# Refined attention of layer 1 as one interleaved stream: score, hidden and refine steps in one order, block-diagonal queries, score copies onto 16 partitions

## The chip, the cores and the metric

One core of a Trainium2 chip runs the whole program, two transformer blocks, in one launch. The metric is the device time of one execution in microseconds. All tensors are float32.

## The reference, cut to what matters

The program runs two blocks; each is a modulated layer norm, an attention, a residual, a layer norm, a mixture of experts, a residual. The change concerns the attention of the second block alone ("refined attention"). With batch 2, N = 1024 positions, 16 heads of 64:

```python
scores = jnp.einsum('bhid,bhjd->bhij', q, k) * scale          # q, k after rope
kerple = -p * jnp.log1p(a * dist[None])                       # a bias by |i - j|, per head
combined = jnp.concatenate([attn_t, kerple_t], axis=-1)       # 32 values per (i, j): 16 heads, twice
hdn = jax.nn.gelu(jnp.dot(combined, w1) + b1, approximate=False)
refined = jnp.dot(hdn, w2) + b2                               # 16 values per (i, j)
scores = scores + kerple[None] + refined
scores = jnp.where(causal[None, None], scores, -jnp.inf)
weights = jax.nn.softmax(scores, axis=-1)
out = jnp.einsum('bhij,bhjd->bhid', weights, v)               # then heads joined, times w_o
```

So between the scores and the softmax stands a small two-layer network over the 16 heads of each (query, key) pair, with 32 hidden values.

## The kernel before, in words

`refined_attention` (line 1182) runs once for each of the two batch entries b. Its queries are cut into 8 tiles of 128; the tiles are taken in the order 3, 4, 2, 5, 1, 6, 0, 7 (`TILES`), and tile T works on `length` = 128 (T + 1) keys, so 512, 640, 384, 768, 256, 896, 128, 1024. Each engine (TensorE, written PE; VectorE, DVE; ScalarE, ACT; GpSimd, POOL; and SyncE, SP, which issues the DMAs) has an order of its own, written out by loops in its block; the engines meet only at semaphores. `BANK` is 512 columns, one PSUM bank; the PSUM tile `ps` has eight.

For each tile:

1. **Scores** (PE `scores`, L1286): for each head one product of 64 rows with `qs` (queries of this tile) and `kT`, two where `length` is over 512. Even heads are moved out of PSUM by ACT (L1370), odd ones by DVE (L1434), into one of six slots of `work`; SP then copies each head by one DMA (L1267) into the arena `rows` so that the 16 heads of a query lie on neighbouring partitions: partitions h, h+16, ..., eight of them. The queries of the next tile are loaded after the last score (L1258).
2. **Hidden** (PE `hidden`, L1295): all DMAs of the tile must have landed. A unit is one group g of 8 queries (16 groups in a tile) and up to 512 keys. Two products of 128 rows with `kron1[0]` and `kron1[1]`, in each of which half of the rows are zero, give the hidden values; DVE adds the bias table (L1444) and writes `work`, ACT applies Gelu (L1376). PSUM holds two such pairs (`hp`, banks 0 to 3).
3. **Refine** (L1304), four units later (`LAG = 4`): two products with `kron2`, each of 64 output partitions; POOL has meanwhile added the bias to the raw scores (L1422), DVE adds the two and takes the row maxima (L1451).
4. **Softmax**: after a batch of groups ACT computes their exponentials (L1381), with a switch of its function table before (to the exponential) and after (back to Gelu). For each group DVE inverts the sum (L1473) and scales the row (L1475). PE transposes it in blocks of 128 (L1314), ACT writes it back (L1388).
5. **Values** (L1325), output heads moved by ACT and DVE (L1414, L1513), output projection (L1333), residual.

The scores of tile k+1 are computed after nearly all transposes of tile k; hidden units of k+1 begin after values of k. Before it, `project_qkv` makes q, k, v for this b; for b = 1 it first loads `w_qkv` again, into the arena.

Of the kernel before, what the change touches and what calls it, by code (L numbers as in the profile page):

```python
# [252 lines left out]
def project_qkv(core, layer, b, xT, w_qkv, qT, kT, V, ident, extra, q_dram=None,  # L253
# [15 lines left out]
    with ExitStack() as c:  # L269
# [79 lines left out]
        def _(act):  # L349
# [16 lines left out]
            def move_T(t, j):  # L366
                act.wait_ge(T_made[j], t + 1)
                z = Z[:, :].rearrange("p (a q) -> p a q", q=P)
                half = z.shape[1] // 2
                for s in range(2):  # L370
                    nc.scalar.activation(dst[j][:, half * s:half * s + half, bass.ts(t, P)], z[:, half * s:half * s + half, :],
                                         ACT.Copy).then_inc(T_out[j], 1)
# [25 lines left out]
        def _(dve):  # L398
# [54 lines left out]
            if layer == 1:  # L453
                i = TILES[0]
                dve.wait_ge(qT_out, 2 * i + 2)
                nc.vector.tensor_copy(qs[:, :, :], qT[:, :, i * P:(i + 1) * P]).then_inc(q_copied, 1)
# [643 lines left out]
ORIGIN = N - P + P // 2 + NG  # L1100
# [84 lines left out]
def refined_attention(core, b, X, arena, kT, V, w_out, ident, gate, qs, q_stored, q_dram, kron1, kron2, hid_tab, score_tab):  # L1185

# [3 lines left out]
    SLOTS = 6  # L1194
    LAG = 4
    f_in = core.signals("f_in0 f_in1 f_in2 f_in3 f_in4 f_in5")
    (q_in, s_made, s_out_act, s_out_dve, h_made, hid_made, gelu_made, r_made, kerple_added, f_made, max_step,
     max_made, p_made, inverted, p_normed, z_made, z_out, pv_made, oT_out, y_made, x_step, x_done) = core.signals(
        "q_in s_made s_out_act s_out_dve h_made hid_made gelu_made r_made kerple_added f_made max_step "
# [4 lines left out]

    units = [(k, g, at, min(BANK, length[k] - at)) for k in range(NT) for g in range(NG) for at in range(0, length[k], BANK)]
    first_unit = [next(n for n, u in enumerate(units) if u[0] == k) for k in range(NT)] + [len(units)]


    per_batch = [NG // 4 if length[k] > BANK else NG // 2 if length[k] > BANK - P else NG for k in range(NT)]
    batch_units = [per_batch[k] * -(-length[k] // BANK) for k in range(NT)]  # L1210

    z_lag = [batch_units[k] + LAG + 2 for k in range(NT)]
    last_batch = [first_unit[k + 1] - batch_units[k] for k in range(NT)]
    with ExitStack() as c:
        work = core.sbuf(c, "work", [P, SLOTS, N])
        oT = core.sbuf(c, "oT", [P, NP, P])
        mx = core.sbuf(c, "mx", [P, 2, NG])
        nmax = core.sbuf(c, "nmax", [P, NG])
        esum = core.sbuf(c, "esum", [P, NG])
# [10 lines left out]
        row = lambda k, g: rows[:, g, base[k]:base[k] + length[k]]  # L1230
        hs = lambda n: work[:, n % SLOTS, :]
        hp = lambda n, a: bank(2 * (n % 2) + a)
        rp = lambda n: bank(4 + n % 2)
        O = lambda half: bank(4 + half)
        zp = lambda n: bank(6 + n % 2)
        y = bank(6)

        def batch_done(k, n):

            m = n - first_unit[k] + 1  # L1240
            if m <= 0 or m % batch_units[k]:
                return []
            q = m // batch_units[k]
            return list(range((q - 1) * per_batch[k], q * per_batch[k]))

        def rows_wait(eng, n):

            if n >= SLOTS:
                eng.wait_ge(f_in[n % SLOTS], 16 * (n // SLOTS))

        @block.sync
        def _(sp):
            sp.wait_ge(q_stored, 16 * NT * (b + 1))
            for k in range(NT):
                i = TILES[k]
                if k:
                    sp.wait_ge(s_made, H * k)
                    sp.dma_start(qs[:, :, :], q_dram[:, :, i * P:(i + 1) * P]).then_inc(q_in, 16)  # L1258
                if k >= 2:
                    sp.wait_ge(pv_made, k - 1)  # L1260
                for h in range(H):
                    n = H * k + h
                    if h % 2 == 0:
                        sp.wait_ge(s_out_act, n // 2 + 1)
                    else:
                        sp.wait_ge(s_out_dve, n // 2 + 1)
                    sp.dma_start(rows[h:h + P - H + 1:H, :, base[k]:base[k] + length[k]],  # L1267
                                 work[:, n % SLOTS, 0:length[k]]).then_inc(f_in[n % SLOTS], 16)

        @block.tensor  # L1270
        def _(pe):
            def scores(k):
                if k:
                    pe.wait_ge(q_in, 16 * k)
                    pe.wait_ge(hid_made, 2 * first_unit[k])
                for h in range(H):
                    n = H * k + h
                    if h >= 2:
                        if h % 2 == 0:
                            pe.wait_ge(s_out_act, n // 2)  # L1280
                        else:
                            pe.wait_ge(s_out_dve, n // 2)
                    r = slice(DH * (h % 2), DH * (h % 2) + DH)
                    for at in range(0, length[k], BANK):
                        w = min(BANK, length[k] - at)
                        last = nc.tensor.matmul(bank(2 * (h % 2) + at // BANK)[:, 0:w], qs[r, h // 2, :],  # L1286
                                                kT[r, h // 2, at:at + w], start=True, stop=True)
                    last.then_inc(s_made, 1)

            def hidden(n):  # L1290
                w = units[n][3]
                if n >= 2:
                    pe.wait_ge(hid_made, 2 * (n - 1))
                for a in range(QA):
                    last = nc.tensor.matmul(hp(n, a)[:, 0:w], kron1[a][:, :], F(n), start=True, stop=True)  # L1295
                last.then_inc(h_made, 1)

            def refine(n):
                w = units[n][3]
                pe.wait_ge(gelu_made, n + 1)  # L1300
                if n >= 2:
                    pe.wait_ge(f_made, n - 1)
                for a in range(QA):
                    last = nc.tensor.matmul(rp(n)[64 * a:64 * a + 64, 0:w], kron2[:, 0:64], hs(n)[:, a * BANK:a * BANK + w],  # L1304
                                            start=True, stop=True)
                last.then_inc(r_made, 1)

            def transpose(n):
                k, g, at, w = units[n]
                pe.wait_ge(p_normed, NG * k + g + 1)  # L1310
                if n >= 2:
                    pe.wait_ge(z_out, n - 1)
                for c in range(0, w, P):
                    last = nc.tensor.transpose(zp(n)[:, c:c + P], F(n)[:, c:c + P], ident[:, :])  # L1314
                last.then_inc(z_made, 1)

            def values(k):
                pe.wait_ge(z_out, first_unit[k + 1])
                pe.wait_ge(f_made, first_unit[k + 1])
                blocks = length[k] // P  # L1320
                for jb in range(blocks):
                    at = base[k] + jb * P
                    for h in range(H):
                        j = h // 2
                        last = nc.tensor.matmul(O(j // 4)[DH * (h % 2):DH * (h % 2) + DH, (j % 4) * P:(j % 4 + 1) * P],  # L1325
# [11 lines left out]
            for k in range(NT):  # L1337
# [3 lines left out]
                for n in range(lo, hi + LAG):  # L1341
                    if n < hi:
                        hidden(n)
# [366 lines left out]
```

## Time and profile before

| | |
|---|---|
| median of 3 runs | 3470.76 us (3467.4 to 3472.03) |
| the profiled execution's own time | 3465.95 us |
| its span | 3464.2 us |
| refined attention, b = 0 (1120.7 to 2121.1) | 1000.4 us |
| refined attention, b = 1 (2197.1 to 3192.7) | 995.6 us |
| PE busy over the span | 2911.6 us (84%) |
| DVE / ACT / POOL busy | 1811.0 / 1465.9 / 453.4 us |
| granted TensorE clock, mean | 0.869 of full speed |

Times within the profile count from the span's start. A float32 product shows as two MATMUL records (a transpose as one). Records of neighbours overlap, so what a product takes in a stream is read from the distance between starts.

### The profile page before, as it was taken

The numbers are of one execution on the slowest core, as the hardware profiler recorded it, in microseconds if no ns is written. First come the engines' busy times: TensorE is split into PE (matmuls) and PEld (weight loads), VectorE is DVE, ScalarE is ACT, GpSimd is POOL, SyncE is SP. The second block draws the span as 40 slices with busy tenths as digits, with TensorE's granted clock in tenths as the row PEclk, the third lists the DMA queues.
The fourth block names the chain that finished last, engine by engine and source line by source line (L and its number), as shares of the span: only waits on it lengthen the run. The fifth ranks groups of instructions, "written<-read, shape, count | busy, mean of one in ns | idle before, by whom it ended". The sixth has DMA issues, their size and how long they took to land. (4 is left out here: it accounts for less than half of the span.)

```text
span 3464.2 us, 36003 instructions
## 1 busy us (share of the span) xinstructions
PE 2911.6 (84%) x12125; PEld 1357.4 (39%) x12125; DVE 1811.0 (52%) x3519; ACT 1465.9 (42%) x2268; POOL 453.4 (13%) x430
## 2 busy tenths in 40 slices
PE   6999999959988778888788598688869879777798
PEld 3333433333434243445335235234434434324443
DVE  6677767753345335444354164255426335355698
ACT  4554555423433336345345163245436335345121
POOL 0000000000004202121031032222102112031000
PEclk9999999979998778888799598689879879788799
DMA  1000000002111231221401401421240320301243
GB/s 48 1 1 1 0 1 1 1 3 74 55 59 49 54 67 23 51 50 31 78 14 30 87 1 39 83 40 28 43 79 9 59 55 19 78 20 30 52 98 79
DMA packets 91887, 137.59 MB, mean 40 GB/s; under 512 B 10744, under 2 KB 64416, under 8 KB 88224
## 3 DMA queue, kind: packets, MB, share of 16 engines
q1 hardware_dynamic: 91728, 135.54, 18.2%
q8 instruction: 91, 1.49, 0.2%
q14 instruction: 68, 0.56, 0.1%
HBM read 50.26 MB, written 9.76 MB: 17 GB/s over the span
## 5 line engine op out<-in xcount | busy, mean ns | idle before, releaser
L1295 PE MATMUL ps<-arena,kron 128*128 128x512 f32 (+3 forms) x1536 | 594.0, 515 | 163.7 <-DMA arena<-work 136.2
L1444 DVE TENSOR_TENSOR work<-ps,hid_tab 128x512 f32<-128x512 f32 (+3 forms) x768 | 391.1, 552 | 452.4 <-PE ps L1295 450.2
L1422 POOL TENSOR_TENSOR arena<-arena,score_tab 128x512 f32<-128x512 f32 (+3 forms) x384 | 364.1, 949 | 1561.5 <-PE ps L1295 1561.1
L1376 ACT ACTIVATE work<-work 128x1024 f32<-128x1024 f32 (+3 forms) x384 | 320.8, 843 | 544.0 <-DVE work L1444 543.4
L1286 PE MATMUL ps<-kT,qs 64*128 64x512 f32 (+3 forms) x768 | 377.0, 744 | 142.3 <-ACT work L1370 85.4
L1295 PEld LDWEIGHTS ps<-arena,kron 128*128 128x128 f32 x1536 | 262.9, 196 | 406.0 <-issue 285.2
L555 ACT ACTIVATE ca_p<-ca_s,exp_shift 128x1024 f32<-128x1024 f32 x256 | 271.9, 1112 | 250.5 <-PE ca_s L498 250.5
L1304 PE MATMUL ps<-work,kron 128*64 128x512 f32 (+3 forms) x1536 | 330.9, 512 | 6.7 <-DVE mx L1451 6.5
L1434 DVE TENSOR_SCALAR work<-ps 128x640 f32<-128x640 f32 (+7 forms) x128 | 97.0, 758 | 408.6 <-DMA arena<-work 320.9
L1286 PEld LDWEIGHTS ps<-kT,qs 64*128 64x128 f32 x768 | 151.0, 263 | 357.8 <-ACT work L1370 174.0
L567 DVE TENSOR_TENSOR ca_acc<-ca_acc,ca_p 128x1024 f32<-128x1024 f32 x192 | 233.1, 1214 | 72.1 <-ACT ca_p L555 65.1
L1314 PE MATMUL ps<-ident,arena 128*128 128x128 f32 x1152 | 227.9, 330 | 50.6 <-ACT arena L1388 36.9
L498 PE MATMUL ca_s<-qT,kT 64*128 64x512 f32 x1024 | 258.6, 624 | 3.9 <-PEq L65 3.6
L509 PE MATMUL ca_o<-ca_p,V 128*64 128x512 f32 x1024 | 247.5, 605 | 0.0
L1314 PEld LDWEIGHTS ps<-ident,arena 128*128 128x128 f32 x1152 | 148.1, 163 | 219.4 <-issue 171.6
L1370 ACT ACTIVATE work<-ps 128x640 f32<-128x640 f32 (+7 forms) x128 | 83.0, 649 | 339.3 <-DMA arena<-work 212.1
L1451 DVE CUSTOM_DVE_ANT_0 arena<-ps,arena 128x512 f32<-128x512 f32 (+3 forms) x384 | 210.2, 550 | 30.0 <-PE ps L1304 29.9
L1388 ACT ACTIVATE arena<-ps 128x512 f32<-128x512 f32 (+3 forms) x384 | 181.1, 485 | 76.9 <-PE ps L1314 72.3
L1381 ACT ACTIVATE arena<-arena,nmax 128x512 f32<-128x512 f32 (+7 forms) x256 | 195.9, 767 | 7.8 <-DVE nmax L1467 7.4
L819 DVE TENSOR_TENSOR g<-g,wb 128x512 f32<-128x512 f32 x128 | 88.0, 692 | 157.8 <-ACT g L807 157.8
L498 PEld LDWEIGHTS ca_s<-qT,kT 64*128 64x128 f32 x1024 | 89.8, 189 | 168.2 <-issue 88.9
L1304 PEld LDWEIGHTS ps<-work,kron 128*64 128x64 f32 x1536 | 77.3, 135 | 196.7 <-issue 99.2
(239 smaller groups left out, 3185.8 us busy)
## 6 DMA issues: line engine op xcount, KB each, us to landing
arena<-work SPq DMA_DIRECT2D x32, 512.0 KB
wb<-expert_weights SPq DMA_DIRECT2D x32, 512.0 KB, 6.4
arena<-work SPq DMA_DIRECT2D x32, 448.0 KB
arena<-work SPq DMA_DIRECT2D x32, 384.0 KB
arena<-work SPq DMA_DIRECT2D x32, 320.0 KB
wb<-expert_weights SPq DMA_DIRECT2D x8, 1024.0 KB, 6.3
queries<-arena SPq DMA_DIRECT2D x16, 512.0 KB, 3.5
arena<-work SPq DMA_DIRECT2D x32, 256.0 KB
```

What stands on the lines that cost most here:

```text
L498: last = nc.tensor.matmul(S[n % 2][:, s * BANK:(s + 1) * BANK], kT[r, a, kb * P:(kb + 1) * P], qT[r, a, half * BANK:(half + 1) * BANK], st ...
L509: last = nc.tensor.matmul(O[g % 2][DH * s:DH * s + DH, :], V[:, kb, 2 * a + s, :], probs[n % RING][:, s * BANK:(s + 1) * BANK], start=(kb ...
L555: nc.scalar.activation(probs[n % RING][:, :], S[n % 2][:, :], ACT.Exp, bias=room[:, a:a + 1]).then_inc(exp_made, 1)
L567: nc.vector.tensor_tensor(acc[g % 2][:, :], before[:, :], probs[n % RING][:, :], op=ALU.add).then_inc(acc_step, 1)
L1286: last = nc.tensor.matmul(bank(2 * (h % 2) + at // BANK)[:, 0:w], qs[r, h // 2, :], kT[r, h // 2, at:at + w], start=True, stop=True)
L1295: last = nc.tensor.matmul(hp(n, a)[:, 0:w], kron1[a][:, :], F(n), start=True, stop=True)
L1304: last = nc.tensor.matmul(rp(n)[64 * a:64 * a + 64, 0:w], kron2[:, 0:64], hs(n)[:, a * BANK:a * BANK + w], start=True, stop=True)
L1314: last = nc.tensor.transpose(zp(n)[:, c:c + P], F(n)[:, c:c + P], ident[:, :])
L1376: nc.scalar.activation(h2, h2, ACT.Gelu).then_inc(gelu_made, 1)
L1422: nc.gpsimd.tensor_tensor(F(n), F(n), score_tab[:, start:start + w], op=ALU.add).then_inc(kerple_added, 1)
L1444: nc.vector.tensor_tensor(hs(n)[:, a * BANK:a * BANK + w], hp(n, a)[:, 0:w], hid_tab[:, start:start + w], op=ALU.add).then_inc(hid_made, 1)
L1451: nc.vector.tensor_tensor_reduce(out=F(n), in0=rp(n)[:, 0:w], in1=F(n), scale=1.0, scalar=2 * NEG, op0=ALU.add, op1=ALU.max, accum_out=mx[ ...
```

## The change

The whole attention of one b becomes one list of steps, made in Python before any instruction is written. A step is either S (an *entry*: scores of two head pairs) or H (a unit as above), and every engine walks the same list. New or changed:

- **Block-diagonal queries.** `qs` is now [128, 8, 2, 128]: heads a and a+8 are paired on the two partition halves (`w_qkv` is loaded with its columns reordered for that, in five DMAs in place of one), and for half a tile (f, 64 queries) the other half's places are zero. One product of 128 rows gives two heads of 64 queries.
- **Entries.** An entry is two such products over the keys that the half tile can see (`width`, cut by causality, in two halves where `length` is over 512). Both are moved by one DVE instruction (L1473 of the new file) into one of two stages (`stage` and part of `xT`), and SP copies each with a DMA onto 16 partitions, 8 groups each (L1318).
- **One PSUM ring.** Scores and hidden products share banks 0 to 3, two slots in order of steps (`place`). Refine has one bank (4) in place of two; transposes have three (5 to 7) in place of two; the value sums use 6 and 7, the projection 5.
- **Hidden by halves.** The two hidden products now take only their 64 non-zero rows (partitions 0 to 63 and 64 to 127).
- **Keys cut by causality** for every unit; POOL clears what lies between (`memset`, counted by `padded`).
- **Order.** An S step of the next tile follows each H step while entries are open; the entries of the tile after the current one open once the tile before the current one is projected. `SLOTS, LAG = 5, 3`, in steps. Batches of groups are (5, 5, 4, 2) for lengths over 512, (7, 6, 3) for 384 and 512, (10, 6) for 256, all 16 for 128; DVE inverts the sums of a batch in one instruction.
- **Next queries** go through `stage[0]` and DVE copies them into the two halves of `qs` (`spread`).

The core of the diff (the rest carries index arithmetic and waits):

```diff
-    SLOTS = 6
-    LAG = 4
+    SLOTS, LAG = 5, 3
...
+    cuts = lambda k, end: [(0, end)] if length[k] <= BANK else [(0, length[k] // 2), (length[k] // 2, end - length[k] // 2)]
+    entries = [(k, f, at, w, pair) for k in range(NT) for f in range(2) for at, w in cuts(k, width(k, HG * f + HG - 1))
+               for pair in ((0, 4), (1, 5), (2, 6), (3, 7))]
...
-                    sp.dma_start(rows[h:h + P - H + 1:H, :, base[k]:base[k] + length[k]],
-                                 work[:, n % SLOTS, 0:length[k]]).then_inc(f_in[n % SLOTS], 16)
+                for x, a in enumerate(pair):
+                    sp.dma_start(rows[a:a + P - NP + 1:NP, HG * f:HG * f + HG, base[k] + at:base[k] + at + w],
+                                 stage[j % 2][:, x * BANK:x * BANK + w]).then_inc(f_in[j % 2], 16)
...
+                for x, a in enumerate(pair):
+                    last = nc.tensor.matmul(hp(m, x)[:, 0:w], qs[:, a, f, :], kT[:, a, at:at + w], start=True, stop=True)
...
-                    last = nc.tensor.matmul(hp(n, a)[:, 0:w], kron1[a][:, :], F(n), start=True, stop=True)
+                    half = slice(64 * a, 64 * a + 64)
+                    last = nc.tensor.matmul(hp(m, a)[:, 0:w], kron1[a][half, :], F(n)[half, :], start=True, stop=True)
...
+            for m in range(END):
+                if at_step(m, "H") is not None:
+                    hidden(m, at_step(m, "H"))
+                if at_step(m, "S") is not None:
+                    scores(m, at_step(m, "S"))
+                if m in refined_at:
+                    refine(refined_at[m])
...
+                if m - LAG - 1 in ends:
+                    k, lo, hi = ends[m - LAG - 1]
+                    for g in range(lo, hi):
+                        exponential(k, g)
...
+            def invert(k, lo, hi):
+                dve.wait_ge(p_made, NG * k + hi)
+                nc.vector.reciprocal(esum[:, k % 2, lo:hi], esum[:, k % 2, lo:hi]).then_inc(inverted, hi - lo)
+                dve.wait_ge(inverted, NG * k + hi)
```

The list of steps for one b, in the order of the tiles (a dot is a step without either, then 18 steps that only finish):

```
SSSSHSHSHSHSHSHSHSHSHSHSHSHSHSHSHSHSHSHSHSHSHSHSHSHSHSHSHSHSHHHHHHHHHHHHHHHHHHHHHHHHHHHHHHHHHHHHSSSS
HSSSSHSHSHSHSHSHSHSHSHSHSHSHSHSHSHSHSHHHHHHHHHHHHHHHHHHHHHHHHHHHHHHHSSSSHSSSSHSHSHSHSHSHSHSHSHSHSHSH
SHSHSHSHSHHHHHHHHHHHHHHHHHHHHHHHHHHHHHHH.SSSSHSSSSHSHSHSHSHSHSHSHSHHHHHHHHHHHHHHHHHHHHHHH
```

Three places show it. First PE, where the first tile's scores end and its hidden units begin (`ps<-kT,qs` are scores, `ps<-arena,kron` hidden, `ps<-work,kron` refine). Before:

```order
L1286 MATMUL ps<-kT,qs 128x512 [waits s_out_act]
L1286 MATMUL ps<-kT,qs 128x512 [waits s_out_dve]
L1295 MATMUL ps<-arena,kron_87 128x512 [waits f_in3,f_in4,f_in2,f_in5,f_in1,f_in0]
L1295 MATMUL ps<-arena,kron_88 128x512
L1295 MATMUL ps<-arena,kron_87 128x512
L1295 MATMUL ps<-arena,kron_88 128x512
L1295 MATMUL ps<-arena,kron_87 128x512 [waits hid_made]
L1295 MATMUL ps<-arena,kron_88 128x512
```

Now, the same place:

```order
L1330 MATMUL ps<-kT,qs 128x512 [waits hp_read]
L1330 MATMUL ps<-kT,qs 128x512
L1344 MATMUL ps<-arena,kron_87 128x400 [waits hp_read]
L1344 MATMUL ps<-arena,kron_88 128x400
L1330 MATMUL ps<-kT,qs 128x512 [waits hp_read]
L1330 MATMUL ps<-kT,qs 128x512
L1353 MATMUL ps<-work,kron_89 64x392 [waits gelu_made]
L1353 MATMUL ps<-work,kron_89 64x392
L1344 MATMUL ps<-arena,kron_87 128x408 [waits hp_read]
L1344 MATMUL ps<-arena,kron_88 128x408
```

Scores, hidden and refine now alternate, and every one of the first two kinds waits for DVE to have read the ring's slot of two steps earlier.

Second DVE, at the end of the first batch of groups of the last tile (`mx` and `nmax` are the maxima, `esum` the sums of exponentials, `arena<-arena,esum` the scaling). Before:

```order
L1467 TENSOR_SCALAR nmax<-mx 128x4 [waits max_step]
L1444 TENSOR_TENSOR work<-ps,hid_tab 128x512 [waits r_made,h_made]
L1444 TENSOR_TENSOR work<-ps,hid_tab 128x512
L1451 ISA arena,mx<-ps,arena 128x512 [waits kerple_added,r_made]
L1451 ISA mx 128x1
L1444 TENSOR_TENSOR work<-ps,hid_tab 128x512 [waits r_made,h_made]
L1444 TENSOR_TENSOR work<-ps,hid_tab 128x512
L1451 ISA arena,mx<-ps,arena 128x512 [waits kerple_added,r_made]
L1451 ISA mx 128x1
L1473 RECIPROCAL esum<-esum 128x1 [waits p_made]
L1475 TENSOR_SCALAR arena<-arena,esum 128x1024 [waits inverted]
```

Now:

```order
L1512 TENSOR_SCALAR nmax<-mx 128x5 [waits max_step]
L1492 TENSOR_TENSOR work<-ps,hid_tab 128x440 [waits r_made,h_made]
L1492 TENSOR_TENSOR work<-ps,hid_tab 128x440
L1499 ISA arena,mx<-ps,arena 128x512 [waits kerple_added,r_made]
L1499 ISA mx 128x1
L1492 TENSOR_TENSOR work<-ps,hid_tab 128x512 [waits r_made,h_made]
L1492 TENSOR_TENSOR work<-ps,hid_tab 128x512
L1499 ISA arena,mx<-ps,arena 128x432 [waits kerple_added,r_made]
L1499 ISA mx 128x1
L1516 RECIPROCAL esum<-esum 128x5 [waits p_made]
L1520 TENSOR_SCALAR arena<-arena,esum 128x904 [waits inverted]
```

The batch has five groups in place of four, and one inversion waits for the last exponential of all five; the distance in steps on DVE is the same. On ACT the exponentials have moved one step later against the maxima.

Third SP, after the last score copies of the first tile. Before:

```order
L1267 DMA arena<-work 8x16x512 [waits s_out_act]
L1267 DMA arena<-work 8x16x512 [waits s_out_dve]
L1258 DMA qs<-queries 128x8x128 [waits s_made]
L1267 DMA arena<-work 8x16x640 [waits s_out_act]
L1267 DMA arena<-work 8x16x640 [waits s_out_dve]
```

Now:

```order
L1318 DMA arena<-stage 16x8x512 [waits hp_read]
L1318 DMA arena<-stage 16x8x512
L1318 DMA arena<-xT 16x8x512 [waits hp_read]
L1318 DMA arena<-xT 16x8x512
L1310 DMA stage<-queries 128x8x128 [waits f_in0]
L1318 DMA arena<-stage 16x8x320 [waits hp_read]
```

The query load waits for the landing of the last copy out of its stage, and the copies go to 16 partitions.

## Rows read from the trace of the kernel before

**Rows 1.** Busy times of the two refined attentions (us; counts; then granted clock, DMA share).

```profile
1120.70:2121.10 1000.40, 813.80 (x3776) 401.07 (x3776) 431.37 (x1149) 440.47 (x754) 182.01 (x192) 0.82 0.22 42
2197.10:3192.70 995.60, 810.40 (x3776) 399.07 (x3776) 431.46 (x1149) 440.73 (x754) 182.07 (x192) 0.82 0.22 42
```

**Rows 2.** PE in order of time, the first hidden units of the first tile.

```profile
1169.08 11.47 PE L1295 MATMUL ps<-arena,kron 128*128 128x512 f32 x20 [19.27 <-DMA arena<-work]
```

**Rows 3.** DMA view from 1124 to 1168 us, 40 slices, busy tenths of 16 engines.

```profile
DMA  2455555555555555555555555555999755555555
DMA packets 2829, 4.53 MB, mean 103 GB/s; under 512 B 136, under 2 KB 781, under 8 KB 2829
```

**Rows 4.** PE in order of time, hidden and refine in a stream, 512 and 128 wide.

```profile
1196.11 1.98 PE L1295 MATMUL ps<-arena,kron 128*128 128x512 f32 x4
1198.03 1.08 PE L1304 MATMUL ps<-work,kron 128*64 128x512 f32 x4
1199.04 1.98 PE L1295 MATMUL ps<-arena,kron 128*128 128x512 f32 x4
...
1298.03 0.71 PE L1295 MATMUL ps<-arena,kron 128*128 128x128 f32 x4
1298.67 0.44 PE L1304 MATMUL ps<-work,kron 128*64 128x128 f32 x4
1299.04 1.98 PE L1295 MATMUL ps<-arena,kron 128*128 128x512 f32 x4
```

**Rows 5.** PE in order of time, attention of the first block.

```profile
249.57 1.99 PE L498 MATMUL ca_s<-qT,kT 64*128 64x512 f32 x8
251.49 1.94 PE L509 MATMUL ca_o<-ca_p,V 128*64 128x512 f32 x8
```

**Rows 6.** Groups by line, 1120 to 2122 us: count, busy us, mean ns, idle before.

```profile
L1444 DVE TENSOR_TENSOR work<-ps,hid_tab 128x512 f32<-128x512 f32 (+3 forms) x384 | 195.5, 552 | 225.4 <-PE ps L1295 224.3
L1434 DVE TENSOR_SCALAR work<-ps 128x512 f32<-128x512 f32 (+7 forms) x64 | 48.5, 758 | 204.6 <-DMA arena<-work 161.9 <-PE ps L1286 42.5
L1473 DVE RECIPROCAL esum<-esum 128x1 f32<-128x1 f32 x128 | 20.0, 156 | 10.6 <-ACT arena L1381 10.5
```

**Rows 7.** DVE and ACT in order of time around one batch of the last tile.

```profile
2041.21 1.29 DVE L1444 TENSOR_TENSOR work<-ps,hid_tab 128x512 f32<-128x512 f32 x2 [0.95 <-PE ps L1295]
2042.42 0.68 DVE L1451 CUSTOM_DVE_ANT_0 arena<-ps,arena 128x512 f32<-128x512 f32 x1
...
2039.22 1.06 ACT L1376 ACTIVATE work<-work 128x1024 f32<-128x1024 f32 x1 [1.77 <-DVE work L1444]
2040.29 1.28 ACT L1381 ACT_TABLE_LOAD   x1
2041.59 1.15 ACT L1381 ACTIVATE arena<-arena,nmax 128x1024 f32<-128x1024 f32 x1
...
2046.14 0.57 ACT L1388 ACTIVATE arena<-ps 128x512 f32<-128x512 f32 x1
```

**Rows 8.** PE in order of time, transposes and values of the last tile.

```profile
2087.78 1.09 PE L1314 MATMUL ps<-ident,arena 128*128 128x128 f32 x8
...
2094.07 1.97 PE L1314 MATMUL ps<-ident,arena 128*128 128x128 f32 x8 [4.23 <-DVE arena L1475]
2103.42 14.20 PE L1325 MATMUL ps<-arena,V 128*64 128x128 f32 x256 [0.69 <-ACT arena L1388]
```

**Rows 9.** Columns of rows 1: part of a stream, then a score phase.

```profile
1181.50:1211.00 29.50, 29.50 (x84) 9.02 (x83) 20.31 (x46) 15.98 (x26) 12.25 (x11) 1.00 0.00 0
1363.60:1386.50 22.90, 17.03 (x30) 5.63 (x30) 6.49 (x15) 8.32 (x17) 0.00 (x0) 0.54 0.46 87
```

**Rows 10.** DMA issues of the whole span: count, KB each, median us to landing.

```profile
queries<-arena SPq DMA_DIRECT2D x16, 512.0 KB, 3.5
qs<-queries SPq DMA_DIRECT2D x14, 512.0 KB, 16.8
```

**Rows 11.** PE in order of time, first product after the second load of w_qkv.

```profile
2128.60 3.78 PE L310 MATMUL qkv_u<-arena,qkv_x 128*128 128x512 f32 x4 [8.14 <-DMA arena<-L_attn_w_qkv]
```

More of the change, by code:

```diff
@@ new lines, in refined_attention, with add_entry @@
+    J = len(entries)
+    entry0 = [sum(x[0] < k for x in entries) for k in range(NT + 1)]
+    needs = [max(j for j, x in enumerate(entries) if (x[0], x[1], x[2]) == (k, g // HG, at)) for k, g, at, w in units]
+    sizes = [(5, 5, 4, 2) if length[k] > BANK else (7, 6, 3) if length[k] > 2 * P else (10, 6) if length[k] > P else (NG,)
+             for k in range(NT)]
+    steps, unit_step, ends, turns, value_blocks, o_at, y_at = [], [], {}, [], [], [], []
+    entry = 0
+    entry_step = []
+    def add_entry():
+        nonlocal entry
+        steps.append(("S", entry))
+        entry_step.append(len(steps) - 1)
+        entry += 1
@@ new lines, in open_entries @@
+    def open_entries(k):
+        return entry0[min(k + 2, NT)] if k < 1 or len(steps) > y_at[k - 1] else entry0[k + 1]
+    for k in range(NT):
+        for n in of_tile[k]:
+            while entry <= needs[n]:
+                if entry < open_entries(k - 1 if entries[entry][0] == k else k):
+                    add_entry()
+                else:
+                    steps.append(None)
+            steps.append(("H", n))
+            unit_step.append(len(steps) - 1)
+            if entry < open_entries(k):
+                add_entry()
+        begin = y_at[-1] + 1 if k else 0
+        lo = 0
+        for size in sizes[k]:
+            hi = lo + size
+            last = unit_step[max(n for n in of_tile[k] if units[n][1] < hi)]
+            ends[last] = (k, lo, hi)
+            rate = 2 if hi == NG else 1
+            begin = max(begin, last + LAG + 3)
+            pieces = [(k, g, c) for g in range(lo, hi) for c in range(0, length[k] // P, 4)]
+            turns += [(begin + i // rate, *x) for i, x in enumerate(pieces)]
+            begin = turns[-1][0] + 1
+            lo = hi
+        blocks = [(begin + jb // 3, k, jb) for jb in range(length[k] // P)]
+        value_blocks += blocks
+        o_at.append(blocks[-1][0])
+        y_at.append(o_at[-1] + 1)
@@ L1228, in F @@
             return rows[:, g, base[k] + at:base[k] + at + w]
-        row = lambda k, g: rows[:, g, base[k]:base[k] + length[k]]
+        row = lambda k, g: rows[:, g, base[k]:base[k] + width(k, g)]
         hs = lambda n: work[:, n % SLOTS, :]
[L1232 to L1249, printed above, removed]
+        oT = lambda k: rows[:, HG:HG + NP, base[k]:base[k] + P]
+        front = [m for m in range(len(steps)) if steps[m]]
+        place = {m: i for i, m in enumerate(front)}
+        hp = lambda m, a: bank(2 * (place[m] % 2) + a)
+        rp = bank(4)
+        z = lambda t: bank(5 + t % 3)
+        O = lambda half: bank(6 + half)
+        y = bank(5)
         @block.sync
@@ L1270, in _ @@
         @block.tensor
         def _(pe):
[L1272 to L1288, printed above, removed]
```

381 lines of the change are left out of this document (194 added, 187 removed).

## The prediction

> **What bounds the kernel now.** I read the granted clock and busy times by stretch first, because the change touches only the two refined attentions: they last 1000.4 and 995.6 us, 1996.0 together, and in each PE is busy for about 814 us, DVE for 431, ACT for 440, POOL for 182 [rows 1]. So PE leads, but neither fills the time nor runs at full clock (0.82 granted). Then PE in order of time: inside a tile hidden and refine follow each other without a hole, PE busy for 29.50 of 29.50 us [rows 4, 9], but between the last score product and the first hidden one PE stands for 19.27 us until the score copies have landed [rows 2]. The DMA view of that phase says why: the 16 engines are busy at five tenths, 103 GB/s [rows 3], while each copy goes to 8 partitions. The tile ends the same way, in values, output and the wait for the next tile's copies. Thus two bounds take turns: PE in the streams, and DMA with PE nearly idle between them, where the clock also falls to the lower level for much of the time (0.54 granted, between 1.2 and 2.4 GHz) [rows 9].
>
> **The change part by part**, for one b (192 units, 96 entries).
>
> *PE.* Hidden: a pair of 512 columns costs 1.92 us from start to start, one of 128 costs 0.64; a refine pair, whose halves use different output columns and run side by side, 1.01 and 0.37 [rows 4]. The first block has pairs on separate 64-row halves: eight records, two pairs of 512, in 1.92 us, so 0.96 a pair [rows 5]. I price the new hidden pair like a refine pair, 0.157 us + 1.667 ns a column (the line through 0.37 and 1.01). Causality leaves 66,048 of 73,728 columns: hidden 192 x 0.157 + 110 = 140 us, refine 140. Scores are now 192 full products over 69,632 columns; a full product is half a hidden pair, 0.96 at 512 and 0.32 at 128: 192 x 0.107 + 116 = 137. Transposes: 8 in 1.09 [rows 8], 576 of them with a small surcharge for each of 192 turns: 85. Values: 14.20 us for 8 key blocks [rows 8], 36 blocks: 64. Projections (8 of 2): 16. Sum **582 us**, against 814 busy before.
>
> *DVE.* The bias adds were 195.5 us [rows 6] and shrink to nine tenths. All scores are now moved by DVE, 97 us in place of 48.5 [rows 6], less the cut columns. Inversions fall from 128 to 25, and 7 query spreads come in (2 us each, like two moves of 1024). DVE stays at about 440 us, ACT and POOL fall a little: PE remains the longest, DVE at three quarters of it. I cost the extra moves at nothing while PE covers them; POOL's clearing likewise.
>
> *The wait that is added.* DVE now inverts a batch at once, behind the last of its exponentials. In the last tile: ACT first finishes the Gelu (1.06) of the step after the maxima and a transposed row (0.57), which it starts 1.3 us after the maxima, so the burst begins at about 3.0; the table load 1.28 and five exponentials of 1.14 (four took 4.55) end at 10.0 [rows 7]. DVE needs twice (1.21 + 0.69) us, with small waits 4.4, to arrive. It waits 5.6 us, and with it everything queued behind: the next bias add, then PE, whose ring holds two steps. Before, two steps lasted twice 2.93 us and more [rows 4], the burst had no such lead, and all waits of a b came to 10.6 us [rows 6]. The same working for all 25 batches (exponential 0.39 to 1.14 by length) gives 94 us of waiting. PE runs on for a step or two, so I charge **70** (20 if the ring covered nearly all, 94 if nothing).
>
> *Starts.* Three times (tiles 5, 6, 7) eight entries precede the first two units. An entry holds one of the two stages for its move, 1.0, for its landing, at the 3.5 us of 512 KB [rows 10], and for the issue of its second copy, 0.8 by estimate: 5.3 us, so 2.7 an entry. Eight and the last landing make 25 us with 15 of PE work in it: 30 lost. Four query loads (tiles 4, 2, 1, 0) are issued right after the last copy and DVE waits: a 512 KB transfer lands in 3.5 us alone, 16.8 behind others [rows 10]; I take 6.5 each, near the lower end since only one entry's copies are ahead of it: 26. The first four entries of a b: 6. Together **60** (30 to 90).
>
> *Coupling.* PE waits on DVE and DVE on PE in every one of 307 steps, with one refine bank. Before, with PE the longer by far, a stream lost nothing [rows 9]; I take 4% of PE, **25** (0 to 90).
>
> *Clock.* After a hole of 4.23 us eight transposes took 1.97 in place of 1.09 us, the lower level [rows 8]. If each batch's wait leaves such a hole, a us or so is lost 25 times: **25** (0 to 75). *Tail* after the last unit: **13**.
>
> A b then takes 582 + 70 + 60 + 25 + 25 + 13 = 775 us. Outside: the second weight load, awaited for 8.14 us [rows 11], now has 4096 runs of 256 bytes for q and k; 1024 runs of 512 bytes took 3.5 [rows 10], so up to 14, and I add 6. Four half-width query operations replace one copy before the first scores: 7 for both b. ACT's reordered moves of the queries are hidden by PE in the projection (if they doubled, 19 us would be added beside it).
>
> Sum, against the profiled execution's own 3465.95 us (0.14% under the median of 3470.76): 3465.95 - (1996.0 - 1550) + 13 = **3033 us**.
>
> By the Trainium skill, "TensorEngine Tiling (Array Packing)", Key Properties, changing the tiling mode drains the engine, and this change switches between three modes in nearly every step. Rows 5 show two modes alternating without a visible price, so the sum leaves it out; the rival below prices it.
>
> **The rivals.**
> 1. *Slower: the clock stays low.* Holes of 4 to 6 us return every batch, and PE meets them at 1.2 GHz as in today's score phases. PE work of 582 at a granted share c plus 193 of other terms equals today's 998 at c = 0.72; below that it is slower. At 0.62 a b takes 1132: 3747 us. For it: 0.54 in a sparse phase; against: 1.00 in a stream [rows 9], and 0.82 is today's mean with holes up to 19 us [rows 1, 2]. 9%.
> 2. *The switches of tiling cost.* Records overlap by 0.07 us (1.99 long, 1.92 apart [rows 5]); without that at four switches for each of 192 units, 54 us a b: 3141. If the halves ran one after the other, a hidden pair would cost two full products and a b 121 us more: 3275. Against: rows 5. 8%.
> 3. *Copies stay on half the DMA engines.* Then 35.6 MB at 103 GB/s are 346 us a b, and an entry of 452 columns 4.5 us against some 3.9 of PE in an S-H pair (hidden 0.91, refine 0.91, scores 1.72, a transposed row 0.4): some 60 us a b, 3153 us. Rows 3 only show 8 partitions. 5%.
> 4. *Better: the waits are covered.* DVE has a quarter of slack and the ring hides the inversions: 582 + 60 + 13 + 25 = 680 a b, 2843 us. For it: DVE is idle for 225.4 us before its bias adds today [rows 6] and would still have slack; against: the order on ACT. 20%.
>
> On rival 3, the Trainium skill ("DMA: Bandwidth & Descriptors", Why a DMA increments its semaphore by 16) has a DMA use the largest number of engines up to 16 that divides both outer sizes, here 8 before and 16 after; the half-busy engines of rows 3 agree.
>
> **How the numbers follow.** My forecast has 58%. Its own terms reach from 639 to about 900 us a b with not all bounds met at once; with the better rival below and the priced switches above, the range is 2830 to 3290. Outside lie rival 1, most of it, and the far ends. A difference under 0.2% is about what a measurement of this kernel cannot tell from none; it would need the losses to grow by 215 us a b exactly: 2%. Faster is all but rival 1: 89%. Slower 9%.
>
> **What would show it.** PE busy near 600 us a b at full clock, with hidden pairs about 1 us at 512 columns. DMA at more than five tenths while copies run, in short bursts spread over the stream, no wait of 10 us or more on score copies except at a b's start and before tiles 5, 6, 7. DVE idle before the inversion, about 50 times 3 to 4 us, released by ACT, with PE waiting behind it for the ring. DVE waiting for the query load eight times in all, 4 to 8 us each. Granted clock of the two stretches 0.85 or more. The prediction is wrong if hidden pairs stay near 1.9 us, if the clock falls under 0.75, or if DVE's waits exceed 150 us a b.

## The result, and the profile after

The changed kernel takes **3138.68 us** (median of 4 runs, 3137.85 to 3139.29) against 3469.38 (3467.4 to 3472.03): a ratio of 0.9046, 95% interval 0.9031 to 0.9062, faster. The profiled execution took 3137.85 us, its span 3136.1. That lies in the range, 105 us above the forecast of 3033.

The gain is in the two refined attentions, now 834.9 and 826.0 us (1660.9 in place of 1996.0); all else grew by 7 us (1475.2 of the span in place of 1468.2). Busy times by stretch (length, then PE, PE's weight loads, DVE, ACT, POOL, then granted clock, DMA share, GB/s), first the two attentions, to be read beside [rows 1], then four pieces around one batch of the last tile:

```profile
1125.20:1960.10 834.90, 666.31 (x3776) 337.63 (x3776) 441.19 (x1096) 385.32 (x694) 190.00 (x312) 0.86 0.17 48
2038.10:2864.10 826.00, 661.43 (x3776) 334.17 (x3776) 440.38 (x1096) 384.98 (x694) 189.99 (x312) 0.87 0.18 48
...
1840.00:1862.70 22.70, 21.41 (x80) 6.25 (x78) 18.85 (x37) 10.54 (x12) 11.83 (x15) 1.00 0.34 93
1862.70:1866.50 3.80, 0.01 (x2) 0.00 (x0) 0.00 (x0) 3.80 (x8) 0.32 (x1) 1.00 0.00 0
1866.50:1873.30 6.80, 5.55 (x16) 2.23 (x16) 6.49 (x11) 3.95 (x6) 1.35 (x1) 0.50 0.00 0
1873.30:1890.00 16.70, 16.48 (x78) 5.83 (x76) 12.48 (x30) 9.96 (x13) 7.61 (x9) 1.00 0.00 1
```

The lower four follow one batch: a stream in which PE is nearly always busy, 3.8 us in which ACT works (and POOL for 0.32) while PE and DVE stand, then 6.8 us in which PE is busy for 5.55 but at half the full clock, then a full stream again. In order of time ACT shows what PE and DVE stood for, its *burst*: a table load, the batch's five exponentials and the load back to Gelu, in one piece.

```profile
1859.09 0.94 ACT L1412 ACTIVATE work<-work 128x880 f32<-128x880 f32 x1 [1.89 <-DVE work L1492]
1860.04 1.28 ACT L1416 ACT_TABLE_LOAD   x1
1861.34 1.05 ACT L1416 ACTIVATE arena<-arena,nmax 128x904 f32<-128x904 f32 x1
...
1865.52 1.06 ACT L1416 ACTIVATE arena<-arena,nmax 128x936 f32<-128x936 f32 x1
...
1866.69 1.28 ACT L1412 ACT_TABLE_LOAD   x1
1867.98 1.06 ACT L1412 ACTIVATE work<-work 128x1024 f32<-128x1024 f32 x1
```

and DVE and PE at the same place:

```profile
1857.81 0.17 DVE L1512 TENSOR_SCALAR nmax<-mx 128x5 f32<-128x5 f32 x1
...
1861.32 0.08 DVE L1499 DVE_READ_ACCUMULATOR2_ANT mx<- 128x1 f32 x1
1866.77 0.19 DVE L1516 RECIPROCAL esum<-esum 128x5 f32<-128x5 f32 x1 [5.37 <-ACT arena L1416]
```

```profile
1860.68 1.02 PE L1344 MATMUL ps<-arena,kron 64*128 64x448 f32 x4
1861.63 1.08 PE L1353 MATMUL ps<-work,kron 128*64 128x512 f32 x4
1867.75 1.11 PE L1368 MATMUL ps<-ident,arena 128*128 128x128 f32 x4 [5.04 <-DVE arena L1520]
1868.79 2.08 PE L1344 MATMUL ps<-arena,kron 64*128 64x512 f32 x4
1870.80 1.73 PE L1353 MATMUL ps<-work,kron 128*64 128x440 f32 x4
```

DVE stands for 5.37 us at the inversion (the prediction worked out 5.6 for this tile), PE for 5.04 behind it, and the first hidden pair after it, 512 columns wide, takes 2.01 us from start to start; the one before, 448 wide, takes 0.95, and at the full clock a pair of 512 takes 1.06 (in the rows of f1 below). The waits of the whole span (waiter, what it waited for, us in total, times, longest) behind the added wait, the copies and the queries:

```profile
DVE esum L1516 <- ACT arena L1416: 179.8, 46, 6.1
PE ps L1368 <- DVE arena L1520: 109.4, 22, 6.7
PE ps L1344 <- DMA arena<-xT: 86.2, 14, 7.7
PE ps L1353 <- DVE mx L1499: 57.1, 36, 5.9
PE ps L1330 <- DVE qs L1482: 47.5, 8, 7.0
DVE qs L1482 <- DMA stage<-queries: 38.8, 8, 5.4
```

The first, second and fourth are the wait that was added (PE's transposes wait for the scaled rows, its refine for a DVE that stands at the inversion); the third is score copies, the last two the query loads. The copies run on nearly all engines now, in bursts; the DMA view from 1125 to 1145 us (40 slices) and, from the list of issues, the time to landing stand against [rows 3]:

```profile
DMA  0000000000007996899300389878980000000000
...
arena<-stage SPq DMA_DIRECT2D x4, 224.0 KB, 3.1
```

**Where a b goes.** PE's records and the granted clock of each stretch, added up, split a b into three parts that sum to its length: PE work reduced to full clock, PE idle, and what the lower level cost (half of the PE time that lies in stretches at 0.50). For b = 0, in us, with the experiments (the column "at 0.50" is the whole time at the lower level):

| kernel | median us | ratio, 95% interval | b = 0 | work | idle | at 0.50 | lost to it |
|---|---|---|---|---|---|---|---|
| before | 3469.38 | 1 | 1000.4 | 697 | 187 | 351 | 117 |
| predicted | 3033 | | 775 | 582 | 168 | | 25 |
| after | 3138.68 | 0.9046 (0.9031, 0.9062) | 834.9 | 577 | 169 | 229 | 89 |
| e1_exp_early | 3024.51 | 0.8722 (0.8707, 0.8736) | 779.0 | 579 | 124 | 178 | 76 |
| e2_invert_late | 3042.56 | 0.8778 (0.8763, 0.8793) | 785.2 | 578 | 129 | 195 | 78 |
| e3_hidden_full | 3216.98 | 0.928 (0.9262, 0.9299) | 871.3 | 660 | 146 | 170 | 65 |
| e4_half_engines | 3220.28 | 0.929 (0.9271, 0.9308) | 872.5 | 578 | 209 | 265 | 86 |
| e5_both | 3026.09 | 0.8732 (0.8715, 0.8749) | 775.6 | 580 | 128 | 175 | 68 |
| e7_filler | 3113.14 | 0.897 (0.8949, 0.8991) | 820.9 | 609 | 132 | 193 | 80 |
| e8_q_early | 3128.16 | 0.9021 (0.9005, 0.9036) | 828.8 | 577 | 164 | 225 | 87 |
| e9_all | 3027.31 | 0.873 (0.8715, 0.8744) | 778.9 | 579 | 128 | 182 | 73 |
| f3_no_table | 3070.37 | 0.8851 (0.8821, 0.8882) | 796.3 | 578 | 135 | 202 | 83 |
| f1_both_lag4 | 2976.66 | 0.8587 (0.8573, 0.8601) | 751.4 | 577 | 118 | 141 | 56 |
| f2_early_filler | 3007.69 | 0.8688 (0.8665, 0.8711) | 762.3 | 612 | 100 | 114 | 51 |
| f4_both_lag4_filler | 2962.88 | 0.8546 (0.8532, 0.8561) | 742.9 | 609 | 92 | 97 | 42 |

So of the 165 us by which this b is shorter, 119 are PE work, 28 clock and only 18 idle time: one stream removed the long holes (19.27 us [rows 2]) and put about 30 short ones in their place.

### The profile page after: what moved, and what is told of

The parts are those of the page before. It is cut to its first block and busy times, and to the rows that moved or that the text cites. A ratio compares the mean times of both kernels' runs of the same rounds, so it can differ in the third digit from the quotient of the medians.

```text
span 3136.1 us, 36225 instructions
## 1 busy us (share of the span) xinstructions
PE 2617.3 (83%) x12125; PEld 1230.8 (39%) x12125; DVE 1837.8 (59%) x3419; ACT 1367.0 (44%) x2148; POOL 471.5 (15%) x670
## 5 line engine op out<-in xcount | busy, mean ns | idle before, releaser
L1412 ACT ACTIVATE work<-work 128x896 f32<-128x896 f32 (+28 forms) x384 | 298.2, 777 | 667.2 <-DVE work L1492 666.6
L1492 DVE TENSOR_TENSOR work<-ps,hid_tab 128x320 f32<-128x320 f32 (+32 forms) x768 | 358.7, 510 | 266.8 <-PE ps L1344 265.0
L1344 PE MATMUL ps<-arena,kron 64*128 64x448 f32 (+36 forms) x1536 | 368.8, 564 | 86.2 <-DMA arena<-xT 86.2
L1454 POOL TENSOR_TENSOR arena<-arena,score_tab 128x448 f32<-128x448 f32 (+28 forms) x384 | 354.3, 924 | 516.1 <-PE ps L1344 516.1
L1353 PE MATMUL ps<-work,kron 128*64 128x448 f32 (+36 forms) x1536 | 341.6, 526 | 67.5 <-DVE mx L1499 57.1
L1330 PE MATMUL ps<-kT,qs 128*128 128x448 f32 (+7 forms) x768 | 312.0, 536 | 52.2 <-DVE qs L1482 47.5
L1368 PE MATMUL ps<-ident,arena 128*128 128x128 f32 x1152 | 237.5, 333 | 125.0 <-DVE arena L1520 109.4
L1344 PEld LDWEIGHTS ps<-arena,kron 64*128 64x128 f32 x1536 | 134.3, 212 | 222.0 <-issue 175.1
L1499 DVE CUSTOM_DVE_ANT_0 arena<-ps,arena 128x448 f32<-128x448 f32 (+28 forms) x384 | 195.7, 510 | 33.4 <-PE ps L1353 30.0
L1330 PEld LDWEIGHTS ps<-kT,qs 128*128 128x128 f32 x768 | 146.7, 217 | 161.4 <-issue 120.9
L1416 ACT ACTIVATE arena<-arena,nmax 128x392 f32<-128x392 f32 (+51 forms) x256 | 182.1, 712 | 16.0 <-DVE nmax L1512 15.5
L1473 DVE TENSOR_SCALAR stage<-ps 128x896 f32<-128x896 f32 (+7 forms) x96 | 87.7, 913 | 121.8 <-issue 76.9
```

Source lines behind the costliest of these rows:

```text
L1330: last = nc.tensor.matmul(hp(m, x)[:, 0:w], qs[:, a, f, :], kT[:, a, at:at + w], start=True, stop=True)
L1344: last = nc.tensor.matmul(hp(m, a)[:, 0:w], kron1[a][half, :], F(n)[half, :], start=True, stop=True)
L1353: last = nc.tensor.matmul(rp[64 * a:64 * a + 64, 0:w], kron2[:, 0:64], hs(n)[:, a * BANK:a * BANK + w], start=True, stop=True)
L1368: last = nc.tensor.transpose(z(t)[:, (c - c0) * P:(c - c0 + 1) * P], rows[:, g, at:at + P], ident[:, :])
L1412: nc.scalar.activation(h2, h2, ACT.Gelu).then_inc(gelu_made, 1)
L1454: nc.gpsimd.tensor_tensor(F(n), F(n), score_tab[:, start:start + w], op=ALU.add).then_inc(kerple_added, 1)
```

## The experiments

Each changes the changed kernel as shown. The ratio of each is to the kernel before on the same chip.

**Is the batch's wait the largest loss?** e1 lets ACT start a batch's exponentials one step earlier; e2 lets DVE invert, and PE transpose, one step later.

```diff
-                if m - LAG - 1 in ends:
-                    k, lo, hi = ends[m - LAG - 1]
+                if m - LAG in ends:
+                    k, lo, hi = ends[m - LAG]
```

> The exponentials of a batch are taken one step earlier on ACT, the step of the maxima, everything else as in the changed kernel. Theory A (DVE's wait for the exponentials opens the holes on PE, and the clock falls in them): the burst starts some 2.5 us sooner against the maxima, DVE's wait before the inversions falls from 180 to under 70 us over both b, the time at the lower clock shrinks with it, and the time falls by 110 to 190 us, to 2950 to 3030 us. Theory B (the three engines are balanced and the wait only uses up slack): the wait turns up elsewhere and the time stays above 3105 us.

```diff
-            begin = max(begin, last + LAG + 3)
+            begin = max(begin, last + LAG + 4)
...
-                for back in (2, 3):
+                for back in (3, 4):
```

> The inversion and scaling of a batch come one step later on DVE, and the transposes of that batch one step later on PE; the exponentials stay where they are. Theory A: a step of some 2 us is taken off most of 46 waits, so the wait falls from 180 to about 80 us and the time to 2990 to 3060 us. Theory B: above 3105 us. If e1 gains and this does not, it is not the wait but the place of the exponentials in ACT's order.

Measured 3024.5 and 3042.6 us, both in the ranges of theory A. The wait falls from 179.8 to 83.2 and 99.0 us, less than the "under 70" and "about 80" that were expected; of e1:

```profile
DVE esum L1516 <- ACT arena L1416: 83.2, 39, 4.2
PE ps L1368 <- DVE arena L1520: 52.3, 22, 4.4
```

Either step of distance alone is worth about 100 us. Idle time fell by 45 and 40 us in the first b, and the loss to the clock by another 13 and 11.

**Both, and both with the query load moved.** e5 joins the two edits. e8 alone issues the next queries' load before the last entry's copies in place of after them, and e9 is e5 with that.

> Both moves together: exponentials one step earlier on ACT, inversion, scaling and transposes one step later. Theory A: the wait before the inversions, 180 us in the changed kernel and 83 and 99 us with one move each, falls under 25 us, and the time to 2930 to 2990 us. Rival: the later transposes pile up at each tile's end, and it stays within 15 us of the 3024.5 us of the earlier exponentials alone.

> The changed kernel, with the load of the next tile's queries issued before the last entry's copies of a tile in place of after them. Theory: DVE waits eight times for that load, 38.8 us in all, and PE 47.5 us behind it; the load comes about one S-H pair sooner, so both nearly go and the time falls by 25 to 45 us, to 3094 to 3114 us. Rival: the last entry's copies are now late instead: within 8 us.

> Both moves and the earlier query load. If the gains add: the time of both moves less 25 to 45 us, 2890 to 2960 us. If they share the same slack: the same as both moves alone.

Measured 3026.1, 3128.2 and 3027.3: e5 and e9 are no better than e1 alone, and e8's interval touches that of the changed kernel. In e8 the load was still awaited 30.7 us by DVE in place of 38.8, and PE waited 40.5 behind it in place of 47.5. In e5 the inversion's wait is nearly gone and another stands in its place:

```profile
PE ps L1353 <- ACT work L1412: 70.1, 33, 3.4
...
DVE esum L1516 <- ACT arena L1416: 18.5, 24, 2.5
```

PE's refine now waits for a Gelu, which stands behind the exponentials on ACT: 70.1 us, where the changed kernel had 9.3 and e1 3.4. All three fell short of the gain that was expected. e5 lies where its rival put it, but by this wait for Gelu and not by transposes at a tile's end; e9 equals e5, as if they shared the same slack; e8, by the medians, gains 10.5 us, more than its rival allows and less than its theory.

**Is it ACT's burst?** f3 takes the table loads out of the burst: the hidden function is a copy in place of Gelu.

```diff
-                nc.scalar.activation(h2, h2, ACT.Gelu).then_inc(gelu_made, 1)
+                nc.scalar.activation(h2, h2, ACT.Copy).then_inc(gelu_made, 1)
```

> The changed kernel with the hidden Gelu replaced by a plain copy on ACT (the hidden values are then the biased sums themselves, so the output is another function of the inputs). ACT then has no function table to switch before and after each batch of exponentials; the copies should last as long as the Gelus did. Theory (DVE's 179.8 us of waiting before the inversion of sums is the length of ACT's burst, of which one table load of 1.28 us stands in each of about 46 waits): the wait falls by about 46 x 1.28 = 59 to some 120 us, the Gelu behind the burst comes 1.3 us earlier too, PE's holes fall by 50 to 90 us in both b together and the low-clock time with them: 3030 to 3090 us. Rival (the table loads run in time in which ACT would wait for the maxima anyway, and only the exponentials count): the wait stays above 160 us and the time above 3115 us.

f1 leaves the burst as it is and gives the Gelu behind it one step more until its refine, on top of e5.

```diff
-    SLOTS, LAG = 5, 3
+    SLOTS, LAG = 5, 4
```

> Exponentials a step earlier, inversion a step later, and refine four steps behind hidden in place of three (same five slots of work). Without the last of the three the time was 3026.1 us and PE's refine waited 70.1 us in both b for the Gelu that stands behind ACT's burst. Theory (the burst delays Gelu, and three steps of lag give no cover): with a fourth step this wait falls under 25 us, the low-clock time falls by 40 us or more, and the time is 2940 to 3000 us. Rival (five slots of work then bind: the bias add of a unit waits for the refine of the unit five before, which now comes a step later, or the ring does): the refine wait moves to hidden or DVE, and the time is 3010 to 3060 us.

Both came out as the theory had them. f3 took 3070.4 us, its inversion wait 118.8; its copies last as long as the Gelus did (776 and 777 ns in the mean), so that of ACT's work only the loads are gone:

```profile
DVE esum L1516 <- ACT arena L1416: 118.8, 42, 5.5
```

So the table loads carry 61 of the 179.8 us (46 x 1.28 = 59). f1 took 2976.7 us: the refine waits 1.5 us for Gelu, the inversion's wait is small, and in the last tile PE now runs through 21 us without a hole (1801.4 to 1823.2; the last four rows below are a piece of it):

```profile
DVE esum L1516 <- ACT arena L1416: 28.3, 26, 2.7
...
PE ps L1368 <- DVE arena L1520: 21.9, 16, 2.8
...
PE ps L1353 <- ACT work L1412: 1.5, 4, 0.5
```

```profile
1802.93 1.13 PE L1344 MATMUL ps<-arena,kron 64*128 64x512 f32 x4
1803.99 1.08 PE L1353 MATMUL ps<-work,kron 128*64 128x512 f32 x4
1805.00 0.66 PE L1368 MATMUL ps<-ident,arena 128*128 128x128 f32 x4
1805.58 1.06 PE L1344 MATMUL ps<-arena,kron 64*128 64x472 f32 x4
```

**Is the clock a loss of its own?** e7 adds PE work and removes none: before each wait for score copies PE does five score products more, 4.8 us, whose result nobody uses.

```diff
                         if landed:
+                            if s == 0 and m and steps[m - 1] and steps[m - 1][0] == "S" and (n == 0 or steps[m - 2] and steps[m - 2][0] == "S"):
+                                for x in range(FILL):
+                                    nc.tensor.matmul(hp(m, x % 2)[:, 0:BANK], qs[:, x, 0, :], kT[:, x, 0:BANK], start=True, stop=True)
                             pe.wait_ge(f_in[s], 32 * landed)
```

> The changed kernel, with five score products more (4.8 us at full clock) in each of the seven places of a b where PE waits for the landing of score copies after a row of entries (6 us each); their results are overwritten. Theory (a hole makes the clock fall and PE then pays in the stretch behind it): the time at the lower clock falls by 50 to 90 us over both b and the time by 15 to 50 us, to 3090 to 3124 us, though PE does more. Rival (the clock is not what the holes cost, or the stretch behind a hole is not bound by PE): within 6 us of the changed kernel, or slower.

Measured 3113.1: 25 us faster, with 32 us more PE work in each b.

```profile
PE ps L1348 <- DMA arena<-xT: 17.9, 14, 2.5
```

The wait for copies falls from 86.2 to 17.9 us as PE works through it; the sum of work and idle hardly moves (746 and 741 us in the first b, 742 and 742 in the second), and the time at the lower level falls from 229 to 193 us and from 214 to 198. The profiled executions differ by 22 us: 17 lie in the two attentions, of which 12 to 13 are clock, and 5 outside them, where nothing was changed. f2 and f4 put the same products on e1 and on f1.

> Exponentials a step earlier and the five extra score products before each wait for score copies (their result is not used). Alone the first gave 3024.5 us and the second 25.6 us against the changed kernel, although PE did 63 us more. Theory (the two touch different holes, and what the filler gives is the clock behind the seven waits per b): 2985 to 3010 us, low-clock time 150 to 165 us per b in place of 178 and 185. Rival (the waits for copies are what the shorter order now meets later anyway, so the two do not add): 3018 us or more.

> The four edits together: exponentials a step earlier, inversion a step later, refine four steps behind hidden, and the five extra score products before each wait for score copies. The first three gave 2976.7 us, with 83.2 us of PE waiting for score copies (14 times, longest 8.0), of which the products should cover all but 18, as in the two runs that had them. Theory: the products themselves add nothing in time, since they fill those holes, and the low-clock time falls from 140.7 us per b to about 100, of which half a us of PE work per us returns: 2940 to 2965 us. Rival (with one step more of lag the stream recovers by itself, and the products only add their 60 us of PE work against 65 us of holes): 2970 us or more.

Measured 3007.7 (its interval meets that of e1) and 2962.9 (just below that of f1). f2's time at the lower level fell further than expected, to 114 and 123 us, but its time lies at the upper end of the expected range. f4 is the fastest kernel of this study, 14.5% under the kernel before and 5.6% under the changed one:

```profile
1123.30:1866.20 742.90, 651.32 (x3846) 333.75 (x3846) 440.68 (x1096) 379.23 (x694) 191.28 (x312) 0.94 0.20 54
1944.10:2692.00 747.90, 659.29 (x3846) 335.47 (x3846) 439.98 (x1096) 379.31 (x694) 191.44 (x312) 0.92 0.19 54
```

**What are the two parts of the change worth that PE and DMA saw?** e3 gives hidden its 128 rows back, e4 makes of each copy two, onto 8 partitions each.

```diff
-                    last = nc.tensor.matmul(hp(m, a)[:, 0:w], kron1[a][half, :], F(n)[half, :], start=True, stop=True)
+                    last = nc.tensor.matmul(hp(m, a)[:, 0:w], kron1[a][:, :], F(n), start=True, stop=True)
```

> The hidden products take all 128 rows again, half of them zeros in the weights, as before the change; all else as in the changed kernel. Theory: the 64-row halves run side by side, so this adds some 121 us of PE work a b at full clock, less what its busier clock gives back: 3290 to 3400 us, with a hidden pair of 512 columns at 1.9 us. Rival: switching between tilings drains the engine and eats the gain: under 3190 us.

```diff
-                    sp.dma_start(rows[a:a + P - NP + 1:NP, HG * f:HG * f + HG, base[k] + at:base[k] + at + w],
-                                 stage[j % 2][:, x * BANK:x * BANK + w]).then_inc(f_in[j % 2], 16)
+                    for lo in (0, P // 2):
+                        sp.dma_start(rows[a + lo:a + lo + P // 2 - NP + 1:NP, HG * f:HG * f + HG, base[k] + at:base[k] + at + w],
+                                     stage[j % 2][lo:lo + P // 2, x * BANK:x * BANK + w]).then_inc(f_in[j % 2], 16)
```

> Each score copy is cut into two DMAs of 8 partitions each, four an entry (SP issues twice as many, some 2.6 us an entry). Theory: the DMA engines are busy at five tenths at most while copies run, entries land 2 to 4 us later, which costs at the starts of b and before tiles 5, 6, 7 and partly in S-H stretches: 3150 to 3270 us. Rival: the copies are hidden anyway: within 15 us of the changed kernel.

e3 took 3217.0 us, 78 more than the changed kernel: under its expected range, above the rival's. Its PE rows show that a full-row pair costs about 1.6 times a half pair, 1.50 us from start to start at 448 columns where that took 0.95:

```profile
1700.30 1.67 PE L1343 MATMUL ps<-arena,kron 128*128 128x448 f32 x4
1701.80 0.60 PE L1367 MATMUL ps<-ident,arena 128*128 128x128 f32 x4
1702.24 0.61 PE L1330 MATMUL ps<-kT,qs 128*128 128x128 f32 x4
```

Hidden work rose by 92 us a b (147 to 240), its neighbours' fell by 9, so work rose by 83; but half of that came back: idle time fell by 22 and the loss to the clock by 24. PE's waits behind the inversion fell from 109.4 to 88.3 us (transposes) and from 57.1 to 43.8 (refine) in both b, which fits a slower PE that reaches the same batches later.

e4 took 3220.3 us, as expected. The waits of PE for copies and for the queries:

```profile
PE ps L1345 <- DMA arena<-xT: 149.4, 14, 14.6
PE ps L1331 <- DVE qs L1483: 67.4, 8, 11.2
```

They were 86.2 and 47.5, so they grew by 83 us in both b, as much as the time. The DMA view of the same first copies (1123 to 1145 us, 1.84 MB as in the view above) has the engines at three to five tenths, without a break, where the view above has bursts of up to nine:

```profile
DMA  0000000000034555555554544545454455555200
```

This edit also doubles the copies that SP issues; what that adds to the 82 us was not measured by itself.

## Why the prediction was right or wrong

**PE work: right.** 582 predicted, 577 measured: hidden 147 (140), refine 140 (140), scores 127 (137), transposes 84 (85), values 64 (64), projections 16 (16). The misses of hidden and scores, 7 and 10 us, happen to cancel. The half-row pairs do run side by side as rows 5 had it: 1.06 us for 512 columns, 1.01 predicted.

**The added wait: right, but for its path to PE.** 94 us of DVE waiting a b predicted, 89.9 measured (179.8 in both), 46 times at a mean of 3.9; PE's share of it, (109.4 + 57.1) / 2 = 83 us, against the 70 charged. The prediction had PE stop at the ring of two steps. In the trace it hardly ever does (1.0 us in both b, for a slot of score products); it stops earlier in its order, at the transposes of the batch, whose rows DVE has not scaled, and at refine's one bank. e1, e2 and f3 show that it hangs on ACT's burst and on the steps of distance given to it.

**Starts: right.** 60 predicted; the waits for copies and queries make (86.2 + 47.5) / 2 = 67. The longest wait for copies is 7.7 us, under the 10 that the prediction set.

**Coupling and tail: too high.** 38 predicted; of 169 us idle 83 and 67 are accounted for, about 19 are left. So all idle terms together were 168 predicted, 169 measured. That they meet so closely is luck: single terms were off by 13, 7 and -19.

**Clock: the step that failed.** "If each batch's wait leaves such a hole, a us or so is lost 25 times: 25 (0 to 75)". Measured are 89 and 84 us a b, beyond its upper bound. Both factors were small. The count left out the holes of copies and queries: both b together have 59 stretches at the lower level, and 57 of them begin in or just after a hole of PE of 1.6 us or more. The size was taken from one turn of transposes (1.97 in place of 1.09 [rows 8]), but the lower level outlasts that turn: a stretch lasts 7.5 us in the mean and PE is busy for 5.9 of them, so it costs 2.9. The trace of before had the answer: its first b has 351 us at the lower level with PE busy for 234 of them, 117 lost, and rows 9 show such a piece (0.54 granted over 22.9 us, PE busy for 17.03), which the prediction read as "PE nearly idle". And the prediction did not agree with itself: 0.85 granted, which it named as the sign, allows up to 0.15 x 775 = 116 us of loss, and 25 would have asked for about 0.97. (The lower end of its own terms is also mis-added: 582 + 20 + 30 + 13 is 645 us, not 639; nothing hangs on it.)

The Trainium skill ("TensorE: Matmul & The Clock Gate", HAM oscillation — how this bites in real kernels) describes a kernel that waits for data before each tile and so pays for the clock's recovery at every tile in place of once; the 59 stretches of this trace agree, and e7 and f4 recover part of it by giving PE work in the holes.

**Outside: +13 predicted, +7 measured** (+2 to +5 in the profiles of the experiments, whose code outside is the same). With 55 us a b more and 6 less outside, 3033 becomes 3137.

**The rivals.** *The clock stays low*: its mechanism is real, its degree was not (0.86 and 0.87 granted; 0.72 was the point where it decides). *The switches of tiling cost*: the halves do not run one after the other (e3). A switch seems to have a price, but a small one: a turn of four transposes before a half-row hidden pair takes 0.59 us (median, full clock), before a full-row one in e3 0.49. The kernel before shows the same pair of times, 0.59 before a refine pair and 0.49 before a hidden one, so a sign of it could have been read ahead (what follows a turn matters within one mode too: 0.44 before scores in e3). Hidden work is 7 us above what was priced, and the neighbours' work falls by 9 where e3 removes one of the modes, so by estimate some 16 us of a b, against the 54 of that rival. The Trainium skill ("TensorEngine Tiling (Array Packing)", Key Properties) has a change of mode drain the engine; the trace bears out no more than this. *Copies on half the engines* did not happen; e4, which brings it about, costs 82 us in place of the 120 by which that rival exceeded the forecast. *The waits are covered* is refuted by the 179.8 us; f1 shows that most of them can be (28.3 us left), which gives 751 us a b, not that rival's 680.

## What to carry to other kernels

Cut a span into work at full clock, idle time and clock loss before summing: on this kernel a short PE hole costs its own length and then about 3 us more, so that many short holes cost half as much again as they show. When one engine carries both a stream's function and a batch's (Gelu and the exponentials here), the burst delays both what waits for the batch and what stands behind it, and here distance paid at both: one step at each of three places (f1) gave 5.2%, the first, the second or both of them without the third at most 3.6%. The third, refine's, was not tried without the other two. A part that removes idle time or work is worth more or less than its own size, as the others refill what it leaves (e3: 83 us of work moved the two b by 36 and 45).

## What the runs showed of the hardware that was not expected

- Stretches at the lower level (0.50, 1.2 of 2.4 GHz) came with PE holes as short as 1.6 us, though most holes were 3 to 7.7; five of the 62 holes over 1.5 us had none.
- Work that nobody uses made the kernel faster: 32 us of it a b, in holes, and 25 us less in all (e7), 14 us less on f1 (f4).
- A table load on ACT took 1.28 us, and the next instruction started 1.30 us after the load's start (1860.04 and 1861.34 above), also on the way back to Gelu (1866.69 and 1867.98).
